# Loop registers set beforehand, constant matrices by ScalarE in the rounds, and the march run to its end with the blends behind it

### What does this kernel compute?

```python
x = x + w0 * take(x, i0) + w1 * take(x, i0 + 1)      # layer 0, i0 and w from cond

def derivative(q, p, drive):                         # layer 1, DT = 0.01
    dq = q - q ** 3 / 3.0 - p + drive + tanh(q) @ coupling.T + bias
    dp = 0.08 * (q + 0.7 - 0.8 * p)
    return dq, dp
for t in range(256):                                 # q, p start at cond
    k1..k4 = rk4 stages of derivative at drive[t]
    q, p = clip(q + DT/6*(..), -20, 20), clip(p + DT/6*(..), -20, 20)
    trace[t] = q
x = x + trace                                        # (8, 256, 512), float32
```

### What was edited?

The loop registers of SP, ACT and PE are set to 1 by a move before the loop and loaded from `again` at the end of its body; the waits on `consts_set` go to the two places where the sweep uses what it guards. Most of the matrices that the sweep needs are made by ACT in rounds 1 and 2 instead of by GpSimd behind the bridge, and three of them by GpSimd ahead of the bridge. The march is no longer interleaved with the blends. ACT takes the drives to half precision right behind the first tanh, interleaved with the coupling matrix's conversion, which was ahead of the rounds. SP asks for the coupling matrix when `x` has landed, not once the second gather is asked for. The warm-up has 32 matmuls, not 24, and a quarter of the reference's sums moves from round 2 to round 3.

```diff
...
 P_REST = sum(a - b for a, b in zip(P_ON_Q, P_HALF))
-WARM_UP = 24
-ASKED_FIRST = 1
+WARM_UP = 32
 SWEEP_BOUND = 8e-2
...
 consts_set, p_begun, y_stored, y_free = (sem(n) for n in ("consts_set", "p_begun", "y_stored", "y_free"))
-gather_asked, bridged = (sem(n) for n in ("gather_asked", "bridged"))
+bridged = sem("bridged")
 act_go, pe_go, sp_go = (sem(n) for n in ("act_go", "pe_go", "sp_go"))
...
 sets = [(b, slice(b * NC // SETS, (b + 1) * NC // SETS)) for b in range(SETS)]
-def keep_on(engine):
-    return lambda: engine.value_load(again[0:1, 0:1], min_val=0, max_val=1)
...
     sp.dma_start(eye[:], identity).then_inc(eye_loaded, 16)
-    sp.wait_ge(gather_asked, 1)
+    sp.wait_ge(x_loaded[SETS - 1], 16)
     for b, cs in sets:
...
     sp.sem_inc(y_stored, 16 * SETS)
-    sp.wait_ge(consts_set, 2)
-    with sp.While(keep_on(sp)):
+    sp_on = sp.alloc_register("sp_on")
+    sp.reg_mov(sp_on, 1)
+    with sp.While(lambda: sp.snap(sp_on, min_val=0, max_val=1)):
         sp.sem_inc(sp_entered, 1)
...
         sp.sem_inc(sp_go, -1)
+        sp.reg_load(sp_on, again[0:1, 0:1])
     sp.wait_ge(y_stored, 16 * SETS)
...
         a.activation(drive_half[:, c], drive[:, c], ACT.Tanh, scale=1.0 / BOUND_DRIVE).then_inc(drive_half_ready, 1)
-    for b, cs in sets:
+    def couple_in_brief(b, cs):
         act.wait_ge(coup_loaded[b], 16)
...
+    def scaled_eye(to, scale):
+        return a.activation(to[:], eye[:], ACT.Copy, scale=float(scale))
     for r in range(ROUNDS_ON_PATH):
...
         a.activation(tanh_pair[:], pair[:, :, 1:], ACT.Tanh, scale=0.5).then_inc(tanh_pair_ready, 1)
+        if r == 0:
+            drive_in_half(0)
+            couple_in_brief(*sets[0])
+            drive_in_half(1)
+            couple_in_brief(*sets[1])
+            drive_in_half(2)
+            drive_in_half(3)
         if r:
...
         if r == 0:
-            for c in range(NC):
-                drive_in_half(c)
             act.wait_ge(cells_driven, NC)
...
             a.activation(tanh_ref[:], pair[:, :, 1:], ACT.Tanh, scale=0.5).then_inc(tanh_ref_ready, 1)
+            for k in range(1, STAGES):
+                scaled_eye(begin_eye[k - 1], BEGIN if k == 1 else -0.5 * BEGIN if k == 2 else -1.5 * BEGIN)
+                scaled_eye(p_of_p[k - 1], P_STAGES[k - 1][0] - P_STAGES[k][0])
+        elif r == REFERENCE + 1:
+            for k in range(1, STAGES):
+                for i in range(k):
+                    scaled_eye(p_of_q[k - 1][i], P_STAGES[k - 1][1 + i] - P_STAGES[k][1 + i])
+            for k in range(STAGES):
+                e = scaled_eye(p_end_eye[k], P_HALF[k])
+            e.then_inc(sweep_eyes_ready, 1)
     act.wait_ge(ref_summed, 1)
...
     act.sem_inc(act_path, 1)
-    act.wait_ge(consts_set, 2)
-    with act.While(keep_on(act)):
+    act_on = act.alloc_register("act_on")
+    act.reg_mov(act_on, 1)
+    with act.While(lambda: act.snap(act_on, min_val=0, max_val=1)):
         act.wait_ge(act_path, 1)
...
         act.wait_ge(norm_step, 1)
+        act.wait_ge(consts_set, 2)
         a.activation(fourth[:], norm_tmp[:], ACT.Square, accum_out=tally[:, 0:1]).then_inc(tallied, 1)
...
         act.sem_inc(act_go, -1)
+        act.reg_load(act_on, again[0:1, 0:1])
 @block.tensor
...
         elif r == 2:
-            reference_sums(range(1, NC)).then_inc(ref_summed, 1)
+            reference_sums(range(1, NC - 1))
         else:
+            reference_sums(range(NC - 1, NC)).then_inc(ref_summed, 1)
             pe.wait_ge(p_low_ready, 1)
...
         base_of_reference(h)
-    pe.wait_ge(sweep_eyes_ready, 1)
-    pe.wait_ge(consts_set, 2)
-    with pe.While(keep_on(pe)):
+    pe.wait_ge(sweep_eyes_ready, 2)
+    pe_on = pe.alloc_register("pe_on")
+    pe.reg_mov(pe_on, 1)
+    with pe.While(lambda: pe.snap(pe_on, min_val=0, max_val=1)):
         for k in range(STAGES):
...
         pe.wait_ge(p_miss_ready, NB)
+        pe.wait_ge(share_eyes_ready, 1)
         for j in range(CELL):
...
         pe.wait_ge(steps_ready, 2)
-        pe.wait_ge(share_eyes_ready, 1)
         for b, cs in sets:
...
         pe.sem_inc(pe_go, -1)
+        pe.reg_load(pe_on, again[0:1, 0:1])
 @block.gpsimd
...
     g.memset(in_cell[:, :, :, 0], 0.0)
-    g.memset(again[:], 1)
     g.memset(left[:], float(SWEEPS))
...
                              in_offset=bass.IndirectOffsetOnAxis(ap=row[:, c:c + 1], axis=0)).then_inc(gathered[c], 16)
-        if c == ASKED_FIRST:
-            pool.sem_inc(gather_asked, 1)
     def scaled_eye(to, scale):
...
     scaled_eye(eye_half, 1.0).then_inc(bump_eyes_ready, 1)
+    scaled_eye(minus_eye, -1.0)
+    scaled_eye(p_kept_eye, P_KEPT)
+    scaled_eye(p_rest_eye, P_REST).then_inc(sweep_eyes_ready, 1)
...
         g.tensor_tensor(in_cell[:, :, :, j], in_cell[:, :, :, j - 1], drive_half[:, :, eighths(j - 1)], ALU.add).then_inc(bridged, 1)
-    scaled_eye(minus_eye, -1.0)
-    for k in range(1, STAGES):
-        scaled_eye(begin_eye[k - 1], BEGIN if k == 1 else -0.5 * BEGIN if k == 2 else -1.5 * BEGIN)
-        scaled_eye(p_of_p[k - 1], P_STAGES[k - 1][0] - P_STAGES[k][0])
-        for i in range(k):
-            scaled_eye(p_of_q[k - 1][i], P_STAGES[k - 1][1 + i] - P_STAGES[k][1 + i])
-    scaled_eye(p_kept_eye, P_KEPT)
-    for k in range(STAGES):
-        scaled_eye(p_end_eye[k], P_HALF[k])
-    scaled_eye(p_rest_eye, P_REST).then_inc(sweep_eyes_ready, 1)
     pool.wait_ge(coup_loaded[1], 16)
...
     march_bound(0)
-    blend(0)
     march_pull(1)
-    blend_next(0)
     march_turn(1)
-    blend(1)
     march_step(1)
-    blend_next(1)
     march_bound(1)
...
     v.tensor_tensor(legs[:], at[:, :, 1:], at[:, :, :MARCH], ALU.subtract).then_inc(legs_ready, 1)
-    blend(2)
     dve.wait_ge(legs_ready, 1)
...
                     held(ramp[:].unsqueeze(1).unsqueeze(2), NC, MARCH, PER_SPAN), ALU.mult).then_inc(plain_ready, 1)
-    blend_next(2)
     dve.wait_ge(plain_ready, 2)
...
     m.then_inc(pair_ready, 1)
-    blend(3)
-    blend_next(3)
+    for c in range(NC):
+        blend(c)
+        blend_next(c)
     dve.wait_ge(p_begun, 1)
...
         dve.wait_ge(growth_ready, NB)
+        dve.wait_ge(consts_set, 2)
         v.tensor_tensor_scan(flat(change), flat(growth), flat(miss), 0.0, ALU.mult, ALU.add).then_inc(change_ready, 1)
...
```

### What does the profiler show before the change?

How to read it: one execution, slowest core, us unless ns; L and a number is a source line. 1 busy time by engine, 2 the same in 40 slices (tenths; PEclk the granted TensorE clock), 3 DMA queues, 4 the chain that set the end, 5 groups by cost and what they waited for, 6 DMA issues and landing times.

```text
span 88.8 us, 1508 instructions; the slowest of 8 cores (85.7 to 88.8 us)
## 1 busy us (share of the span) xinstructions
PE 64.0 (72%) x508; PEld 43.5 (49%) x508; DVE 54.3 (61%) x142; ACT 35.6 (40%) x89; POOL 33.0 (37%) x89
## 2 busy tenths in 40 slices
PE   4999200059999998996069999999894649743940
PEld 4999100059736996661028464755262316523410
DVE  0618008960596889422037358399999999976750
ACT  6019904280134415090064549599870000650000
POOL 7478992019998898999600000000000000000000
PEclk9999995555558996599955599999999999965579
DMA  0499993000000000000000000000000000000033
GB/s 2 34 286 180 291 279 144 0 0 7 0 4 0 0 7 0 0 0 0 0 4 0 0 0 0 7 0 0 0 0 0 0 0 0 0 7 4 0 118 118
DMA packets 1480, 3.31 MB, mean 37 GB/s; under 512 B 320, under 2 KB 448, under 8 KB 1472
## 3 DMA queue, kind: packets, MB, share of 16 engines
q1 hardware_dynamic: 1152, 2.17, 9.9%
q0 software_dynamic: 320, 1.05, 3.8%
HBM read 2.69 MB, written 0.52 MB: 36 GB/s over the span
## 4 chain that ended last, share of the span: by engine, by line
POOL 26%; DVE 25%; PE 19%; issue 11%; DMA 11%; ACT 3%; POOLq 1%; DVEq 0%
DMA near_rows<-table,row 11%; POOL bridge L713 6%; PE bank L605 5%; PE bank L591 4%; POOL p_of_q L695 4%; DVE shift L904 3%; POOL p_end_eye L695 3%; DVE cubic L913 3%; DVE change L963 3%; PE bank L656 2%; POOL coup_half L726 2%; PE bank L610 2%; POOL p_of_p L695 2%; POOL begin_eye L695 2%; DVE drive L741 2%
## 5 line engine op out<-in xcount | busy, mean ns | idle before, releaser
L605 PEld LDWEIGHTS bank<-shift,coup_half 128*128 128x128 f16 x128 | 8.6, 107 | 5.0 <-issue 2.5
L605 PE MATMUL bank<-shift,coup_half 128*128 128x128 f16 x128 | 9.6, 235 | 0.2
L487 PE MATMUL bank<-drive_half,eighth_eye 128*128 128x32 f16 x32 | 2.6, 238 | 9.4 <-ACT drive_half L366 9.4
L479 PE MATMUL bank<-ones 128*128 128x128 f32 x48 | 8.3, 356 | 1.2 <-POOL ones L675 1.2
L479 PEld LDWEIGHTS bank<-ones 128*128 128x128 f32 x48 | 8.1, 269 | 1.2 <-POOL ones L675 1.2
L517 PE MATMUL bank<-drive,eye 128*128 128x512 f32 x8 | 6.0, 868 | 3.0 <-DVE q_end L741 3.0
L487 PEld LDWEIGHTS bank<-drive_half,eighth_eye 128*128 128x128 f16 x32 | 2.2, 126 | 9.5 <-issue 9.5
L591 PE MATMUL bank<-p,minus_eye 128*128 128x512 f32 x4 | 4.1, 1120 | 3.8 <-issue 3.8
L426 ACT ACTIVATE tanh_q<-point 128x512 f32<-128x512 f32 x6 | 3.7, 624 | 4.8 <-DVE point L934 3.4
L458 ACT ACTIVATE norm_tmp<-change 128x1024 f32<-128x1024 f32 x1 | 1.1, 1057 | 10.2 <-DVE change L963 10.2
L713 POOL TENSOR_TENSOR bridge<-bridge,drive_half 128x128 f16<-128x128 f16 x6 | 4.9, 821 | 0.5
(11 more groups left out here) (215 smaller groups left out, 168.5 us busy)
## 6 DMA issues: line engine op xcount, KB each, us to landing
coup<-coupling SPq DMA_DIRECT2D x2, 512.0 KB, 8.2
x_t<-x SPq DMA_DIRECT2D x2, 256.0 KB, 5.2
out<-y SPq DMA_DIRECT2D x2, 256.0 KB, 2.1
eye<-identity SPq DMA_DIRECT2D x1, 64.0 KB, 5.0
near_rows<-table,row POOLq DMA_INDIRECT x4, 8.8
small_t<-small SPq DMA_DIRECT2D x1, 4.0 KB, 2.0
```

The costliest lines, as they stand in the source:

```text
L479: t.matmul(unread, ones[:], ones[:], start=True, stop=True)
L487: t.matmul(of_drive[:, c], eighth_eye[:], drive_half[:, c, eighths(j)], start=c == j == 0, stop=c == NC - 1 and j == L - 1)
L605: m = t.matmul(into[:, c], coup_half[:, j, P * c:P * (c + 1)], shift[:, h, j], start=False, stop=c == j == NC - 1, skip_group_check=k > 0)
```

### How long did it take before?

| | |
|---|---|
| time, median of 3 runs | 90.11 us (89.83 to 90.37) |
| time of the profiled execution | 90.67 us |
| its span, slowest core (others from 85.7) | 88.8 us |
| busy PE / DVE / ACT / POOL | 64.0 / 54.3 / 35.6 / 33.0 us |
| coupling matrix asked for by SP | at 3.44 us |
| `x` first read by DVE | at 6.29 us |
| first blend of the gathered rows | at 13.55 us |
| first matmul of the sweep (L591) | at 45.23 us |
| POOL's share of the chain of waits | 26% |

### Faster or slower?

The kernel now needs 8.9% less time.

The changed kernel takes 82.12 us (median of 4 runs, 81.75 to 82.68; a fifth execution took 82.76), the kernel before 90.24 us beside it (89.83 to 90.53). The ratio is 0.911, with a 95% interval of 0.904 to 0.918: faster by 8.1 us. The forecast was 82.3 us.

What follows compares the result with a forecast made beforehand. The prediction took GpSimd's preparation, not data, to bound the entry into the sweep. Its terms, 90.1 - 3.8 - 1.0 - 3.0 + 0.4, gave 82.7, lowered to 82.3 us for a higher clock in the rounds; range 79.8 to 85.8 us.

Steps and rivals of the forecast that it cites:

- the sweep would start right behind the base of the reference: Entry into the sweep: without GpSimd's preparation ahead of it, the start moves from 45.23 to 41.45 us, 3.8 us gained.
- this step needed both the waits and loads taken from the entry and the matrices taken from GpSimd: Entry into the sweep: waits and loads leave the entry and most matrices leave GpSimd, together credited with 3.8 us.
- About 1 us more from the clock: Sweep's first 6.8 us, at granted clock 0.56 after PE's gap: without it about 1 us gained, vector work soon binding.
- Some 3 us from the earlier drives: Up to the fill: half-precision drives start once blends allow, the last ending at about 16.5 instead of 19.62 us.
- 0.4 us of exposed matrices on ACT: Rounds 1 and 2: ACT's 16 matrices take about 3.4 us, mostly in idle time, perhaps 0.4 us exposed.
- A little more, 0.4 us, for a higher clock in the rounds: Rounds: TensorE may keep a higher clock, a little more gained, taking the forecast from 82.7 to 82.3 us.
- The forecast way to a slower kernel: Late coupling matrix (last drive 0.9 us later), 3.4 us of matrices exposed, low clock stays: 90.6 us; chance of slower 0.02.

### Why was the prediction right, and where its terms were off?

Main cause: the wait at the entry of the sweep. With the waits on the constants moved into the sweep and the loop registers set by a move, and nothing else, the kernel before went from 89.84 to 83.70 us, 6.1 us against the 8.1 that the whole change brings. TensorE (PE) had stood still from 41.45 to 45.23 us, and ScalarE (ACT) with it, for constants that the sweep needs much later, or, like the flag, not at all for a first turn that is always run.

- That the sweep would start right behind the base of the reference, 3.8 us gained: right. After the change the chain goes from one to the other without a gap.
- That this step needed both the waits and loads taken from the entry and the matrices taken from GpSimd: not so, either was enough. With the waits inside the sweep and the 16 matrices back on GpSimd behind the bridge the kernel took 82.24 us, no different from 82.12. With the matrices on ACT and the wait and the register load back at the entry, GpSimd was done at 31.7 us and no gap was left in the chain (82.86 us, 80.91 to 84.07). The trace of before could have told the first: the last matrix was ready at 37.43 and the last part of the half-precision coupling matrix at 39.43 us, both ahead of PE's own last work.
- About 1 us more from the clock, since vector work would soon bind: this step failed in its size. In the profiled core the first stage, from the first sweep matmul to the first one of `p_ends`, took 6.7 us before at a granted clock of 0.56, for most of it the lower of its two levels (1.2 and 2.4 GHz), behind 3.7 us of standing; after, 3.57 us at 1.00. That is 3.1 us; in the other seven cores, which took 5.3 to 6.2 us before, it is 1.7 to 2.6 us. Filler matmuls that kept PE busy in the gap, with the wait left in place, brought the granted clock to 1.00, the stage to 4.43 us and the time from 89.84 to 88.23 us. So 2.1 of the 3.1 us are the clock's alone. The other 0.9 us or so came since ACT's first tanh no longer waits at the entry: in the filler run PE waited 0.62 us for the vector work behind it, and after the change that work is ready before the sweep's first matmul. The Trainium skill, "TensorE: Matmul & The Clock Gate", Part 1 on the HAM clock gate, says that the default state is throttled and activity releases it; the filler run agrees.
- Some 3 us from the earlier drives: over-sized in the profiled core. The last drive ended at 17.45 us, not at 16.5, because the last two drives wait for the conversion of the coupling matrix's second half, which landed 2 us later than before. That is 2.2 us gained, and the rounds widened it to 3.6 us (PE's cell-drive matmul of the second round starts at 23.26 instead of 26.83). Then half of it was given back: 0.6 us up to the fill, with eight reference sums of 1.65 us now ahead of it, and 1.2 us in the fill, where PE needed 7.7 us from its first matmul to the end of the base, against 6.5 before. PE's granted clock was 0.53 to 0.59 from 30 to 38 us. At the end of the base 1.8 us were left; over the eight cores the average is 2.7 us (37.93 against 40.60). With the front end put back (blends inside the march, the coupling matrix asked for behind the second gather and converted ahead of the rounds, the drives behind the first exponentials, 24 warm-up matmuls) the kernel took 84.58 us, so over the slowest cores the front is worth about 2.5 us.
- 0.4 us of exposed matrices on ACT: under 0.1 us was seen ahead of round 3's tanh (`pair` ready at 29.22, tanh at 29.25).
- A little more, 0.4 us, for a higher clock in the rounds: not seen. The granted clock was 0.56 from 18 to 24 us after the change and 0.50 from 18.8 to 27 us before, and then fell again at 30 us, as said.

Sum: the forecast 3.8 + 1.0 + 3.0 - 0.4 = 7.4 us, and 0.4 us for a higher clock in the rounds, came close to the measured 8.1 us (8.7 in the profiled cores) because a first stage 2.1 us under-sized and a front 1.2 us over-sized partly cancelled. The main step was understood; that the time came out within 0.2 us is luck. The forecast way to a slower kernel (late coupling matrix, exposed matrices) did not occur.

Open: why the clock falls in the fill. PE was busy 5.72 of the 6.00 us before that, with 0.25 us as the longest gap shown, and its clock fell to 0.53 all the same; in another core of the same execution (76.6 us span, against 80.1) the same work ran at 1.00 and took 5.24 instead of 7.71 us. These 2.5 us are most of the 3.5 between the two cores. The Trainium skill, "TensorE: Matmul & The Clock Gate", section "HAM oscillation", ties the fall to gaps in which TensorE is idle; the stage behind the 3.7 us gap at the entry of the sweep agrees (0.56), and the fill in these traces doesn't show such a gap. Putting all reference sums into round 2 (81.59 us, 80.47 to 82.62) did not settle whether the kind of matmul ahead of the fall matters. Open too: with the front end put back the kernel, though it has the matrices on ACT and the sums split, took 84.58 us and not less than the 83.70 us of the entry changed alone; in the traces its fill was 0.9 us longer on average.

### What carries over to other kernels?

Ask of every wait ahead of a loop which instruction inside needs what it guards, and put it there: one semaphore, raised last by the engine that ended last, held all others up for data wanted 20 us later or more. Price a standing TensorE twice, by the gap and by the lower clock of what follows, and take the second from how PE-bound the next stage is; in the profiled core it was 2.1 us beside 3.8. Ask also which other engine the same wait holds back; here that was about 0.9 us more. Before moving work off an engine, read when its product is first used; with the wait corrected, moving 16 matrices brought nothing that could be measured, and with the matrices moved the wait left no gap. Two edits against the same gap don't add up.

### What did the runs show of the hardware?

- Ten float32 matmuls of ones, computed for nothing in a gap of 3.8 us, made a kernel faster by 1.6 us (ratio 0.982, 0.978 to 0.987), the granted clock of the stage behind them being 1.00 instead of 0.56.
- With a register load from SBUF ahead of a loop, the chain showed 1.50 us of issue between a late wait's end and the first matmul, and nothing when 1.7 us of matmuls were queued before the load. No run took the load alone away, so how much of the 1.50 us it was is not shown. The Trainium skill, "TensorE: Matmul & The Clock Gate", gives TensorE a queue of 64 entries in its opening table; that the load left no gap behind queued matmuls agrees with that.
- ACT scales a 128x128 float32 matrix into float16 in about 0.2 us each when several follow one another (ten in 27.24 to 29.33 us), GpSimd in about 0.6 us (twelve of them from 24.22 to 31.63 us in the kernel with the matrices put back).
